# Two conditioned linear-attention layers: the attention matrix as diagonal blocks taken straight from PSUM, and an earlier place for the second values

### What is the reference?

```python
xn = layernorm(x);  q, k, v = xn@Wq+bq, xn@Wk+bk, xn@Wv+bv        # keys masked
q = softmax(q.reshape(B,T,H,dh), over dh);  k = softmax(k.reshape(B,T,H,dh), over T)
attn = einsum('bhse,bhsd->bhed', k, v)      # one dh x dh matrix for each head
y = einsum('bhtd,bhed->bhte', q, attn).reshape(B,T,D)
scale, shift = split(silu(emb) @ film_emb_W + film_emb_b)
h = layernorm(y) * (1 + scale) + shift
return x + silu(h) @ film_out_W + film_out_b
```

### What does the change do?

The mask and the masked copy go. `As` is zeroed once by GpSimd at the start; then, for each unit, ScalarE writes the high part of the diagonal blocks alone, straight from PSUM, in two writes (64-column heads) or four (32-column heads), each over the block's partitions and all four chunks. VectorE writes the low part of each block from PSUM and the high part. The aggregation of the next input's statistics stands before these writes, and its variance after them. In ScalarE's list the high part of v1 moves ahead of the second query part and that of v2 ahead of the last hidden tile; in VectorE's list the low part of v1 moves ahead of the first key part and of the third query tile. GpSimd copies the value scales (`vms`) ahead of the input's low parts.

```diff
+        attn = ps[:, TAIL, :].rearrange("p (c n) -> p c n", n=P)
+        def blocks(ap, L, g):
+            e = HEAD_DIM[L]                                   # (32, 64)
+            return ap[e * g:e * g + e, :, e * g:e * g + e]
+        def blocks_before(L, v):
+            return 4 * v if L == 0 else 2 * v + 2 * B
...
 # GpSimd, at the start: the memsets and affine_selects of diag are removed
+            pool.memset(As[:, :, :, :], 0.0).then_inc(pool_zero, 1)
...
 # GpSimd, step
                 if Bu:
                     y_std(0)
+                if A and Bu:
+                    value_scales()
                 for t in range(NT):
                     if N:
                         x_lo(u + 1, t)
                     if Bu and t < 3:
                         y_std(t + 1)
-                if A:
-                    pool.wait_ge(dve_prep, A[0] + 1)
-                    if Bu:
-                        pool.wait_ge(act_vhi, 4 * u)
-                        pool.wait_ge(dve_vlo, 4 * u)
-                    pool.tensor_copy(vms[:, :], ...).then_inc(pool_vm, 1)
+                if A and Bu is None:
+                    value_scales()
...
 # ScalarE, step
-                act.wait_ge(dve_af, v + 1)
+                act.wait_ge(pe_at, v + 1)
                 if reused(u, 2):
                     act.wait_ge(pe_y, 4 * v)
-                nc.scalar.activation(As[:, HI, :], af[:, :], ACT.Copy).then_inc(act_ahi, 1)
+                else:
+                    act.wait_ge(pool_zero, 1)
+                for g in range(P // HEAD_DIM[Bu[0]]):
+                    nc.scalar.activation(blocks(As[:, HI], Bu[0], g), blocks(attn, Bu[0], g), ACT.Copy, scale=1.0 / PS).then_inc(act_ahi, 1)
...
                     k_hi(1)
                     query_exp(1)
+                    v_hi(1)
                     q_hi(0)
                 h_hi(1)
                 tanh(3)
                 if A:
-                    v_hi(1)
                     query_exp(2)
                     q_hi(1)
                 h_hi(2)
+                if A:
+                    v_hi(2)
                 h_hi(3)
                 if A:
-                    v_hi(2)
                     query_exp(3)
...
 # VectorE, step
-                dve.wait_ge(pe_at, v + 1)
-                if reused(u, 2):
-                    dve.wait_ge(dve_alo, v)
-                stt(af[:, :].rearrange("p (c n) -> p c n", n=P), ps[:, TAIL, :].rearrange("p (c n) -> p c n", n=P), 1.0 / PS,
-                    diag[Bu[0]][:, :].rearrange("p (c n) -> p c n", c=1).to_broadcast((P, NC, P)), ALU.mult, ALU.mult).then_inc(dve_af, 1)
                 if N:
-                    x_mean(u + 1)
-                dve.wait_ge(act_ahi, v + 1)
-                tt(As[:, LO, :], af[:, :], As[:, HI, :], ALU.subtract).then_inc(dve_alo, 1)
+                    x_aggregate(u + 1)
+                for g in range(P // HEAD_DIM[Bu[0]]):
+                    dve.wait_ge(act_ahi, blocks_before(Bu[0], v) + g + 1)
+                    last = stt(blocks(As[:, LO], Bu[0], g), blocks(attn, Bu[0], g), 1.0 / PS, blocks(As[:, HI], Bu[0], g), ALU.mult, ALU.subtract)
+                last.then_inc(dve_alo, 1)
+                if N:
+                    x_variance(u + 1)
...
                 if A:
+                    v_lo(1)
                     k_lo(0)
                     query_after(2)
-                    v_lo(1)
                 silu(2)
```

More of the change, by code:

```diff
@@ L14 @@
 HEADS = (16, 8)
+HEAD_DIM = (32, 64)
 EPS = 1e-5
@@ L61, in build @@
         af = sb("af", [P, D], F32)
-        As = sb("As", [P, 2, D], F16)
+        As = sb("As", [P, 2, NC, P], F16)
         gb = sb("gb", [P, 2, D], F32)
@@ L69, in build @@
         embT = sb("embT", [P, NE, B], F32)
-        diag = [sb(f"diag{L}", [P, P], BF16) for L in range(2)]
         ident = sb("ident", [P, P], F32)
@@ L137, in build @@
         s_xt, s_kt, s_qt, s_ht = ([sem(f"s_{n}{t}") for t in range(NT)] for n in ("xt", "kt", "qt", "ht"))
-        pool_const, dve_pro, act_pro, pe_pro = sem("pool_const"), sem("dve_pro"), sem("act_pro"), sem("pe_pro")
+        pool_const, pool_zero, dve_pro, act_pro, pe_pro = sem("pool_const"), sem("pool_zero"), sem("dve_pro"), sem("act_pro"), sem("pe_pro")
         pe_bias, pe_film, act_abs, act_whi, act_wsc, dve_wlo, pool_wlo, dve_film = (
@@ L158, in build @@
         dve_q, dve_qmax, dve_qs, dve_rq = (sem(f"dve_{n}") for n in ("q", "qmax", "qs", "rq"))
-        dve_vlo, dve_af, dve_alo = (sem(f"dve_{n}") for n in ("vlo", "af", "alo"))
+        dve_vlo, dve_alo = (sem(f"dve_{n}") for n in ("vlo", "alo"))
         dve_yst, dve_yag, dve_fa, dve_fb = (sem(f"dve_{n}") for n in ("yst", "yag", "fa", "fb"))
@@ L396, in _ @@
             pool.memset(part[:, :], 1.0 / (SHIFT * D)).then_inc(pool_const, 1)
-            for L in range(2):
-                pool.memset(diag[L][:, :], 1.0).then_inc(pool_const, 1)
-            pool.wait_ge(pool_const, 5)
+            pool.wait_ge(pool_const, 3)
             pool.affine_select(out=ident[:, :], in_=ident[:, :], compare_op=ALU.not_equal, fill=1.0, base=0,
                                pattern=[[-1, P]], channel_multiplier=1).then_inc(pool_const, 1)
[L402 to L413, removed]
+            pool.memset(As[:, :, :, :], 0.0).then_inc(pool_zero, 1)
             def weight_lo(L, m):
@@ L478, in y_std, with value_scales @@
                     tt(yr_std[:, t:t + 1], yvar[:, t:t + 1], mhalf[:, 0:1], ALU.pow).then_inc(pool_ystd, 1)
+                def value_scales():
+                    pool.wait_ge(dve_prep, A[0] + 1)
+                    if Bu:
+                        pool.wait_ge(act_vhi, 4 * u)
+                        pool.wait_ge(dve_vlo, 4 * u)
+                    pool.tensor_copy(vms[:, :], tab[A[0]][:, bass.ds(A[1], 1), 0:4].rearrange("p a c -> p (a c)")).then_inc(pool_vm, 1)
                 if A:
@@ L498, in step @@
                         y_std(t + 1)
-                if A:
-                    pool.wait_ge(dve_prep, A[0] + 1)
-                    if Bu:
-                        pool.wait_ge(act_vhi, 4 * u)
-                        pool.wait_ge(dve_vlo, 4 * u)
-                    pool.tensor_copy(vms[:, :], tab[A[0]][:, bass.ds(A[1], 1), 0:4].rearrange("p a c -> p (a c)")).then_inc(pool_vm, 1)
+                if A and Bu is None:
+                    value_scales()
                 if Bu:
@@ L912, in x_mean, with x_aggregate @@
             def x_mean(u):
+                x_aggregate(u)
+                x_variance(u)
+            def x_aggregate(u):
                 n0, n1 = count(dve, u), count(dve, 4 * u + 4)
@@ L920, in x_mean, with x_variance @@
                     nc.vector.bn_aggr(xmv[:, t, :], xbs[:, t, :]).then_inc(dve_xag, 1)
+            def x_variance(u):
                 dve.wait_ge(dve_xag, 4 * u + 4)
@@ L1397, in ys @@
                         for n, (a, b) in enumerate(PRODUCTS):
-                            last = mm(ps[:, YBANK[t], P * c:P * c + P], qT[:, a, c, P * t:P * t + P], As[:, b, P * c:P * c + P],
+                            last = mm(ps[:, YBANK[t], P * c:P * c + P], qT[:, a, c, P * t:P * t + P], As[:, b, c, :],
                                       start=(n == 0), stop=(n == 2))
@@ L1455, in step @@
                     output(t)
-            pe.wait_ge(pool_const, 6)
+            pe.wait_ge(pool_const, 4)
             pe.wait_ge(s_rows, 16 * 4)
```

### Where does the old version spend its time?

How to read it: one execution, slowest core, us unless ns; L and a number is a source line. 1 busy time by engine, 2 the same in 40 slices (tenths; PEclk the granted TensorE clock), 3 DMA queues, 4 the chain that set the end, 5 groups by cost and what they waited for, 6 DMA issues and landing times.

```text
span 1715.3 us, 28971 instructions
## 1 busy us (share of the span) xinstructions
PE 1587.9 (93%) x9441; PEld 800.3 (47%) x9441; DVE 1376.2 (80%) x2549; ACT 805.5 (47%) x1382; POOL 1067.9 (62%) x1090
## 2 busy tenths in 40 slices
PE   6669999999999999999999999999999999999995
PEld 2234445544454444454444455444444554444453
DVE  5768886878878778988889877878888888888874
ACT  2534554435444355455555544444554544445541
POOL 2446765655556656667766766766676666666752
PEclk9879999999999999999999999999999999999997
DMA  7526676756766566666676666766656666666543
GB/s 221 144 67 142 145 162 164 171 124 145 181 144 150 122 129 141 142 147 143 142 163 131 140 146 155 151 148 145 146 136 142 147 152 153 147 136 164 106 94 103
DMA packets 598609, 245.67 MB, mean 143 GB/s; under 512 B 544775, under 2 KB 552983, under 8 KB 598509
## 3 DMA queue, kind: packets, MB, share of 16 engines
q1 hardware_dynamic: 590652, 232.89, 60.3%
q10 hardware_dynamic: 7856, 11.54, 2.1%
HBM read 76.44 MB, written 33.69 MB: 64 GB/s over the span
## 4 chain that ended last, share of the span: by engine, by line
PE 62%; DVE 16%; issue 8%; POOL 5%; DMA 5%; SPq 2%; ACT 1%; DVEq 0%; POOLq 0%; ACTq 0%
PE ps L1336 51%; PE ps L1381 4%; PE ps L1398 4%; DVE yh L966 3%; DVE Vs L1022 2%; DVE yh L1018 2%; DVE khl L1026 2%; DVE qf L991 1%; DMA xT<-xh 1%; POOL xh L392 1%; DVE rq L1001 1%; POOL xr L392 1%; DMA x_mid<-xr 1%; POOL qf L392 1%; PE ps L1308 1%
## 5 line engine op out<-in xcount | busy, mean ns | idle before, releaser
L1336 PE MATMUL ps<-wsp,xT 128*128 128x512 f16 x3072 | 683.3, 380 | 40.0 <-DVE Vs L1022 40.0
L1336 PEld LDWEIGHTS ps<-wsp,xT 128*128 128x128 f16 x3072 | 295.5, 98 | 402.6 <-DVE Vs L1022 61.0
L1336 PE MATMUL ps<-xT,wsp 128*128 128x512 f16 x1536 | 357.3, 383 | 0.6 <-DVE wsp L853 0.6
L1336 PE MATMUL ps<-wsp,hT 128*128 128x512 f16 x1536 | 339.5, 381 | 11.2 <-DMA hT<-hhl 11.2
L392 POOL TENSOR_TENSOR xr<-xin,bo 128x512 f32<-128x512 f32 x128 | 174.6, 1394 | 191.8 <-DMA x_mid<-xr 83.7
L595 ACT ACTIVATE kf<-kf,nkmax 128x512 f32<-128x512 f32 x128 | 91.9, 718 | 346.0 <-DVE nkmax L942 345.6
L1336 PEld LDWEIGHTS ps<-wsp,hT 128*128 128x128 f16 x1536 | 151.0, 98 | 194.4 <-DMA hT<-hhl 11.4
L392 POOL TENSOR_TENSOR qhl<-qf,qhl 128x512 f16<-128x512 f32 x128 | 167.3, 1307 | 105.0 <-ACT qhl L640 105.0
L1336 PEld LDWEIGHTS ps<-xT,wsp 128*128 128x128 f16 x1536 | 147.8, 99 | 164.0 <-issue 7.3
L392 POOL TENSOR_TENSOR xh<-xh 128x512 f16<-128x512 f32 x128 | 155.8, 1217 | 97.7 <-ACT xh L587 97.7
L392 POOL TENSOR_TENSOR hhl<-yh,hhl 128x512 f16<-128x512 f32 x128 | 154.2, 1207 | 72.4 <-ACT hhl L616 72.4
(11 more groups left out here) (133 smaller groups left out, 2006.8 us busy)
## 6 DMA issues: line engine op xcount, KB each, us to landing
xin<-in_x SPq DMA_DIRECT2D x16, 1024.0 KB, 5.4
gb<-film_rows SPq DMA_DIRECT2D x32, 512.0 KB, 4.6
x_mid<-xr SPq DMA_DIRECT2D x64, 256.0 KB, 5.0
xin<-x_mid SPq DMA_DIRECT2D x16, 1024.0 KB, 5.5
out<-xr SPq DMA_DIRECT2D x64, 256.0 KB, 4.5
madd<-in_mask_BxS_ik SPq DMA_DIRECT2D x16, 256.0 KB, 3.5
wsp<-in_L_cond_W_emb ACTq DMA_DIRECT2D x4, 1024.0 KB, 6.2
madd<-in_mask_BxSx_fk SPq DMA_DIRECT2D x16, 256.0 KB, 3.5
```

The lines of the kernel that those rows point to most:

```text
L1336: last = mm(ps[:, into, :], stationary(a, k), moving(b, k), start=(n == 0), stop=(n == 11))
```

### How long did it take before?

| | |
|---|---|
| median of 3 runs | 1717.63 us (1713.29 to 1720.05) |
| profiled execution | 1717.0 us, span 1715.3 us |
| TensorE busy | 1587.9 us (93%) |
| VectorE busy | 1376.2 us (80%) |
| GpSimd busy | 1067.9 us (62%) |
| ScalarE busy | 805.5 us (47%) |
| mean granted TensorE clock | 0.984 |
| chain that ended last | TensorE 62%, VectorE 16%, issue 8%, GpSimd 5%, DMA 5% |

### What happened to the run time?

The edit saved 2.5% of the run time.

The changed kernel takes 1674.67 us (median of 4 runs, 1668.89 to 1676.73) beside 1716.61 us before: ratio 0.9754, 95% interval 0.9736 to 0.9771, or 41.9 us less. The profiled execution has a span of 1674.6 us and a mean granted clock of 0.981 (0.984 before). TensorE is busy 1584.2 us, 95% of the span; VectorE 1358.9 us (17.3 us less than before), ScalarE 819.1, GpSimd 1053.7.

The account below looks back on a forecast made before the run. TensorE, busy 93% of the span, was taken as the bound, a step losing only its waits: 1717.6 - 36 - 10 = 1671.6 us, plus about 4 taken back, gives 1676 us, range 1658 to 1698.

Parts of the forecast that it names:

- first term: TensorE's q3 wait for the low part of v1, 39.6 us in 35 waits: 36 us counted as gone.
- its second: Between attention and the first product with As, TensorE waits 15.6 and 4.1 us: 10 of the 19.7 counted as gone.
- The low part of v1 comes 3.5 us earlier in VectorE's list; 36 us go.: VectorE's write ahead of the key part: 3.5 us earlier exceeds q3's longest wait, 2.7; 36 of 39.6 us go.
- ScalarE's high part of v1 also moves ahead, so it should be there in time.: In ScalarE's list: the high part of v1, moved ahead too, should be ready for VectorE's earlier low part; no separate size.
- 10 of the 19.7 us ahead of As go; the waits marked issue are not surely for As.: TensorE between attention and As's first product: 10 of 19.7 us go; the 15.6 us wait, marked "issue", may not be As's.
- half of 3.2: Path to As: four block writes and a final low part take 3.2 us at 0.63 each; half of that estimated.
- VectorE and the banks behind v0 and q2 take some 4 us back.: VectorE, 80% busy, and the banks behind v0 and q2 take back about 4 us of the gain.
- ScalarE, held in its list until v1 is ready, delivers late: about 1735 us.: Strongest opposing case: late query part and hidden tiles; wait reappears before output products, 2 us a step; no own chance given.

### Why the time came out as predicted, and where the reasons did not

The change takes 41.9 us off (1716.6 to 1674.7 us), and 1676 us had been predicted. The main cause is that TensorE no longer stands still ahead of the fourth query tile, q3, and hardly ahead of the first product with the attention matrix: q3's wait for the low part of v1 fell from 31.5 us to none, and the waits ahead of the products with `As` from 21.9 to 6.8. The third query tile, q2, still waits for the low part of v0: 11.1 us, 8.5 before. In the second layer a step is now 46.9 us of matmuls without a gap (48.6 before). Three pieces make it up, each measured on the chip: the value scales moved forward in GpSimd's list, 15.4 us by themselves; the high and the low part of v1 moved forward in ScalarE's and VectorE's lists, 12.9 us on top of the scales (1701.05 to 1688.1); the diagonal blocks, 13.5 us on top of all the moves (12.6 alone).

That the sum came so close is partly luck. Its first term was some 5 us too large (36 us, where q3's waits were 31.5), its second some 5 us too small (10 us, where 15.1 went). And the first term came true only with the value scales, a move that the prediction did not count.

**"The low part of v1 comes 3.5 us earlier in VectorE's list; 36 us go."** The wait went, but 39.6 us were not all q3's: of 40.0 us over the whole span, 8.5 were q2's wait for v0, which does not hang on this move. With all the moves and the old attention path q3's 31.5 us and 3.4 of q2's went; 6.6 came back as waits for the transposed keys, and the time fell by 28.2. The reason was wrong in what carried it. VectorE's move by itself made the kernel 39 us slower, at 1755 us: VectorE then stood 66 us in its list for ScalarE's high part, and its later work, the keys' low parts above all, came late. Of the 32.9 us between the two profiled executions, 15.9 are TensorE's own busy time, at a granted clock of 0.979 for 0.984.

**"ScalarE's high part of v1 also moves ahead, so it should be there in time."** It was there in time, but that was not enough, and here the prediction's account fails. With both moves for v1 VectorE waited 9.9 us for the high parts, but the kernel gained 6.9 us only: ScalarE was itself held at the high part of v0, 41 us in all, by a copy of 0.19 us that GpSimd had late in its list. With that copy moved too the gain was 28.3 us. GpSimd and ScalarE in the second layer, the kernel before:

```profile
1312.86 0.19 POOL L504 COPY vms<-tab 128x4 f32 x1
1313.13 0.69 ACT L632 ACTIVATE Vs<-ps,vms 128x512 f16<-128x512 f32 x1 [1.70 <-POOL vms L504]
```

The changed kernel, at the same place of a step:

```profile
1273.60 0.19 POOL L483 COPY vms<-tab 128x4 f32 x1
...
1283.33 0.69 ACT L635 ACTIVATE Vs<-ps,vms 128x512 f16<-128x512 f32 x1
```

Before, ScalarE idled 1.70 us and ran within 0.3 us of the copy; after, the copy lies 10 us ahead and ScalarE does not wait. Over the kernel before this wait was 42.1 us in 25 places, and it is gone. The profile of the kernel before has the row:

```profile
ACT Vs L632 <- POOL vms L504: 42.1, 25, 2.0
```

The prediction did not name this move at all; it worked from TensorE's waits and VectorE's place in the chain ahead of them. The fourth move, the high part of v2, gave nothing that was measured (1688.17 us with it, 1688.1 without). How the late copy takes the gain from the two v1 moves is shown in part only: of the 23.9 us between the two profiled executions (1709.0 and 1685.1 us), TensorE's busy time is 11.5 and its waits for the keys' transposes 6.9.

**"10 of the 19.7 us ahead of As go; the waits marked issue are not surely for As."** Most of them were for As: with the blocks alone they fell by 14.9 us. One wait of some 4 us (4.6 before) stayed in every run. The path itself, from the first write behind attention to the end of the last low part, took 2.05 to 3.92 us before and takes 1.26 to 2.04 now (the prediction's estimate was half of 3.2). Four things are different on it. The masked copy is gone; VectorE starts on a block while ScalarE is at a later one; the low part now reads PSUM beside one SBUF tile; and the variance of the next input's statistics stands behind the low part. ScalarE and VectorE in the second layer, the kernel before:

```profile
1343.51 0.63 ACT L687 ACTIVATE As<-af 128x512 f16<-128x512 f32 x1 [1.70 <-DVE af L1089]
...
1343.80 1.13 DVE L923 TENSOR_SCALAR xvar<-xmv 128x4 f32<-128x4 f32 x1
1344.84 0.68 DVE L1094 TENSOR_TENSOR As<-af,As 128x512 f16<-128x512 f32 x1
```

The high part was ready at 1344.14 us, but VectorE was at the variance until the low part began at 1344.84. The third difference shows in the first layer before the change. VectorE, TensorE and GpSimd there:

```profile
596.47 2.93 POOL L392 TENSOR_TENSOR xr<-xin,bo 128x512 f32<-128x512 f32 x2 [0.26 <-DMA x_mid<-xr]
596.78 1.50 DVE L1094 TENSOR_TENSOR As<-af,As 128x512 f16<-128x512 f32 x1 [0.20 <-ACT As L687]
...
598.38 0.83 PE L1398 MATMUL ps<-As,qT 128*128 128x128 f16 x12 [1.50 <-issue]
```

All low parts of the kernel before (ns, minimum/median/maximum):

```profile
L1094 DVE TENSOR_TENSOR As<-af,As x32: 676/679/1828, 121.9 to 1682.1; 128x512 f16<-128x512 f32 x32
```

The low part, 679 ns in the median of 32, took 1.50 us there while GpSimd added two SBUF tiles, and TensorE's wait of 1.50 us, marked "issue", ended as it ended. In the changed kernel the four low blocks of a first-layer step took 1.16 us under the same GpSimd work, and the wait was 0.29:

```profile
639.60 1.16 DVE L1102 SCALAR_TENSOR_TENSOR As<-ps,As 32x128 f16<-32x128 f32 x4
```

```profile
640.86 0.83 PE L1409 MATMUL ps<-As,qT 128*128 128x128 f16 x12 [0.29 <-issue]
```

That VectorE's lighter load gave the gain instead is not borne out: with 40.7 us of VectorE time put back off the path, only 8.1 us came back, as q2's wait for the bank of v0, and the waits ahead of As stayed at 7.4 us. How the shorter path's gain divides among the four was not tried.

**"VectorE and the banks behind v0 and q2 take some 4 us back."** About that was given back, but elsewhere too: the wait for the keys' transposes grew from 6.8 to 10.6 us, and q2's wait for v0 from 8.5 to 11.1. The latter lies almost all before 1100 us, where VectorE also prepares the second layer's weights; 0.9 us of it lies behind.

**"ScalarE, held in its list until v1 is ready, delivers late: about 1735 us."** In the changed kernel it did not happen: ahead of the output products TensorE has one wait of 12.8 us, as before (one of 11.2). The mechanism is real, though: with VectorE's move alone, which held VectorE in its list for ScalarE's late result, the kernel took 39 us longer.

### What carries over to other kernels?

An instruction that is moved forward in one engine's fixed list only gains if its inputs are there by then: read the waits of each engine down the chain (TensorE for VectorE, VectorE for ScalarE, ScalarE for GpSimd), since a tiny copy at its end, here 0.19 us, can be worth more than the move that was meant. Test the parts of a reordering one at a time: here one part alone lost 39 us, another alone gained 15, and all the moves together gave 28. Before a wait is counted as one tile's, check which tile it stands ahead of: 8.5 of the 40.0 us were another's. Where only blocks of a matrix are used, write them from PSUM in pieces, so that the second engine can start while the first is at a later piece, rather than mask, copy and split the whole; here that gave 12.6 us alone.

### What did the runs show of the hardware?

In these runs VectorE instructions with both inputs in SBUF stretched while GpSimd worked, and one that read a tile from PSUM kept its time. A full-width instruction with both inputs in SBUF, added to each step of the changed kernel (its row, ns), beside the low part of a value tile from PSUM in the same run:

```profile
L1105 DVE SCALAR_TENSOR_TENSOR af<-part x32: 692/1250/1803, 124.5 to 1655.7; 128x512 f32<-128x512 f32 x32
```

```profile
L1034 DVE SCALAR_TENSOR_TENSOR Vs<-ps,vms,Vs x128: 651/737/752, 93.8 to 1643.9; 128x512 f16<-128x512 f32 x128
```

The four instances of the first that ran beside no full-width GpSimd instruction took 0.69 us; the others took 0.69 to 1.80. With half the columns the added instruction took 424/1002/1531 ns (minimum, median, maximum): half the columns saved some 250 ns of the median of 1250, and more than half of that median lies above its own minimum. The Trainium skill, page "SBUF — State Buffer", section "Who interferes with whom", says that a VectorE instruction with two SBUF inputs contends with a GpSimd instruction that reads SBUF, and that one with at most one SBUF input does not, outside the two-port performance modes. These rows agree with it: 692 to 1803 ns with two SBUF inputs, 651 to 752 with one SBUF tile beside PSUM. From these rows it also follows that an instruction added to load VectorE has to be judged by its busy time in the trace and not by its size.
